# The inversion's two tables made by VectorE in the layout that TensorE streams

### Which function is being tuned?

```python
def _L0_ffn_ref(x, router_w, wg, wu, wd):
    E, K, CF = 8, 2, 1.25
    xf = x.reshape(-1, D)
    capacity = max(1, int(CF * N / E))
    probs = jax.nn.softmax(xf @ router_w.T, axis=-1)
    topw, topi = jax.lax.top_k(probs, K)
    ...
    order = jnp.lexsort((-fw, fe))
    se, sw, st = (fe[order], fw[order], ft[order])
    ...
    disp = jnp.zeros((E, capacity + 1, D), x.dtype).at[se, pos].set(xf[st])
    disp = disp[:, :capacity]
    g = jnp.einsum('ecd,edf->ecf', disp, wg)
    u = jnp.einsum('ecd,edf->ecf', disp, wu)
    eo = jnp.einsum('ecf,efd->ecd', jax.nn.silu(g) * u, wd)
    ...

x = x + 0.5 * _L0_ffn_ref(_layernorm(x), ...)
x = x + _L0_attn_ref(_layernorm(x), ...)
x = x + 0.5 * _L0_ffn_ref(_layernorm(x), ...)
```

### Which lines change?

VectorE now writes `is_hi` with the pair outer and the column innermost, from a small new table `high` (the numbers 0 to 79), and writes the product with the tile's number straight into the first half of `at_hi`. `hi` and `tile_1`, one value per pair, are therefore read with one value held over the 80 innermost elements, where before the 16 innermost elements were neighbours in every operand. ScalarE's second instruction is gone; its first now reads `is_hi` in order. VectorE no longer waits for ScalarE. `is_lo` is as it was, and so are the matmuls.

```diff
+        wide, high = sb("wide", [P, P, G], BF16), sb("high", [P, COLS], BF16)
+        is_lo = [sb(f"is_lo{u}", [P, P, G], BF16) for u in range(2)]
+        is_hi = [sb(f"is_hi{u}", [P, G, COLS], BF16) for u in range(2)]
         at_hi = [sb(f"at_hi{u}", [P, G, 2 * COLS], BF16) for u in range(2)]
...
             done(v.tensor_copy(wide[:, :, :], c("column").unsqueeze(2).to_broadcast([P, P, G])))
+            done(v.tensor_copy(high[:, :], c("column")[:, 0:COLS]))
...
-                over = lambda x, count: x.unsqueeze(1).to_broadcast([P, count, G])
+                each = lambda x: x.unsqueeze(2).to_broadcast([P, G, COLS])
                 need(v, placed, first + n - 1)
-                need(v, at_ready, first + n - 1)
-                v.tensor_tensor(is_hi[u][:, :, :], wide[:, 0:COLS, :], over(hi[:, k, t0:t0 + G], COLS), ALU.is_equal).then_inc(hot_ready, 1)
-                v.tensor_tensor(is_lo[u][:, :, :], wide[:, :, :], over(lo[:, k, t0:t0 + G], P), ALU.is_equal)
+                v.tensor_tensor(is_hi[u][:, :, :], high[:, :].unsqueeze(1).to_broadcast([P, G, COLS]), each(hi[:, k, t0:t0 + G]), ALU.is_equal).then_inc(hot_ready, 1)
+                v.tensor_tensor(is_lo[u][:, :, :], wide[:, :, :], lo[:, k, t0:t0 + G].unsqueeze(1).to_broadcast([P, P, G]), ALU.is_equal)
                 v.wait_ge(hot_ready, 2 * (first + n) + 1)
-                v.tensor_tensor(hi_tile[u][:, :, :], is_hi[u][:, :, :], over(tile_1[:, t0:t0 + G], COLS), ALU.mult).then_inc(hot_ready, 1)
+                v.tensor_tensor(at_hi[u][:, :, 0:COLS], is_hi[u][:, :, :], each(tile_1[:, t0:t0 + G]), ALU.mult).then_inc(hot_ready, 1)
...
-                turned = lambda x: x[n % 2][:, :, :].rearrange("p c g -> p g c")
-                nc.scalar.activation(at_hi[n % 2][:, :, COLS:], turned(is_hi), ACT.Copy, scale=c("place_1"))
-                nc.scalar.wait_ge(hot_ready, 2 * (first + n) + 2)
-                nc.scalar.activation(at_hi[n % 2][:, :, 0:COLS], turned(hi_tile), ACT.Copy).then_inc(at_ready, 1)
+                nc.scalar.activation(at_hi[n % 2][:, :, COLS:], is_hi[n % 2][:, :, :], ACT.Copy, scale=c("place_1")).then_inc(at_ready, 1)
```

More of the change, by code:

```diff
@@ L463, in invert @@
         lo, hi, tile_1 = sb("lo", [P, TOPK, TILES], BF16), sb("hi", [P, TOPK, TILES], BF16), sb("tile_1", [P, TILES], BF16)
-        wide = sb("wide", [P, P, G], BF16)
-        is_lo, is_hi, hi_tile = ([sb(f"{n}{u}", [P, w, G], BF16) for u in range(2)] for n, w in (("is_lo", P), ("is_hi", COLS), ("hi_tile", COLS)))
+        wide, high = sb("wide", [P, P, G], BF16), sb("high", [P, COLS], BF16)
+        is_lo = [sb(f"is_lo{u}", [P, P, G], BF16) for u in range(2)]
+        is_hi = [sb(f"is_hi{u}", [P, G, COLS], BF16) for u in range(2)]
         at_hi = [sb(f"at_hi{u}", [P, G, 2 * COLS], BF16) for u in range(2)]
```

### What did one profiled run look like?

How to read it: one execution, slowest core, us unless ns; L and a number is a source line. 1 busy time by engine, 2 the same in 40 slices (tenths; PEclk the granted TensorE clock), 3 DMA queues, 4 the chain that set the end, 5 groups by cost and what they waited for, 6 DMA issues and landing times. The chain is left out here.

```text
span 3473.8 us, 93417 instructions
## 1 busy us (share of the span) xinstructions
PE 3088.7 (89%) x38298; PEld 2697.6 (78%) x38300; DVE 2409.5 (69%) x5265; ACT 1410.1 (41%) x2992; POOL 1661.0 (48%) x1800
## 2 busy tenths in 40 slices
PE   8449999999956999999999999999884499999998
PEld 8339999999934777777777777777663499999998
DVE  6756666666448888888888888887646566666664
ACT  2053333333323455555554554554440533333333
POOL 2115555555266565565555555654212145555552
PEclk9999999999967999999999999999995599999999
DMA  6602222222100000000000000000001022232221
GB/s 205 179 25 65 67 68 68 67 68 56 25 22 9 18 19 19 19 19 19 18 21 18 19 19 19 16 13 13 14 17 43 25 67 67 67 68 67 68 56 24
DMA packets 122631, 154.42 MB, mean 44 GB/s; under 512 B 27873, under 2 KB 108385, under 8 KB 122081
## 3 DMA queue, kind: packets, MB, share of 16 engines
q1 hardware_dynamic: 82608, 97.03, 8.9%
q0 software_dynamic: 30720, 42.62, 7.5%
q10 hardware_dynamic: 8880, 8.79, 0.7%
HBM read 101.34 MB, written 55.45 MB: 45 GB/s over the span
## 5 line engine op out<-in xcount | busy, mean ns | idle before, releaser
L683 DVE TENSOR_TENSOR act_low<-th,act 128x512 fp32r<-128x512 f32 x320 | 392.7, 1227 | 223.6 <-ACT act L660 223.6
L660 ACT ACTIVATE act<-th 128x512 fp32r<-128x512 f32 x320 | 202.3, 632 | 631.8 <-DVE th L680 631.8
L583 PE MATMUL bank<-dT,wg 128*128 128x256 f32 x1280 | 368.7, 288 | 3.0 <-DVE dT_low L667 3.0
L583 PE MATMUL bank<-wd,act 128*128 128x256 f32 x1280 | 360.5, 282 | 2.1 <-DVE act_low L683 1.8
L583 PE MATMUL bank<-dT,wu_low 128*128 128x256 f32 x1280 | 361.6, 282 | 0.0
L583 PE MATMUL bank<-dT_low,wu 128*128 128x256 f32 x1280 | 361.1, 282 | 0.0
L583 PE MATMUL bank<-dT_low,wg 128*128 128x256 f32 x1280 | 361.1, 282 | 0.0
L583 PE MATMUL bank<-dT,wu 128*128 128x256 f32 x1280 | 360.7, 282 | 0.0
L583 PE MATMUL bank<-dT,wg_low 128*128 128x256 f32 x1280 | 360.6, 282 | 0.0
L583 PE MATMUL bank<-wd_low,act 128*128 128x256 f32 x1280 | 360.4, 282 | 0.0
L583 PE MATMUL bank<-wd,act_low 128*128 128x256 f32 x1280 | 359.4, 281 | 0.0
(11 more groups left out here) (269 smaller groups left out, 8730.2 us busy)
## 6 DMA issues: line engine op xcount, KB each, us to landing
stage<-in_wg SPq DMA_DIRECT2D x16, 1024.0 KB, 4.9
stage<-in_wu SPq DMA_DIRECT2D x16, 1024.0 KB, 5.0
stage<-in_wd SPq DMA_DIRECT2D x16, 1024.0 KB, 5.4
x<-in_x SPq DMA_DIRECT2D x16, 512.0 KB, 5.4
tmp_xn<-xn ACTq DMA_DIRECT2D x16, 512.0 KB, 6.0
x<-tmp_x SPq DMA_DIRECT2D x64, 128.0 KB, 2.1
out<-x SPq DMA_DIRECT2D x64, 128.0 KB, 1.7
tmp_xn<-xn SPq DMA_DIRECT2D x64, 128.0 KB, 1.9
```

Source lines behind the costliest of these rows:

```text
L583: m = nc.tensor.matmul(out, left[x].bitcast(F32R), right[y].bitcast(F32R), start=first and n == 0, stop=last and n == 2)
L660: nc.scalar.activation(act_[par][0][:, 2 * r:2 * r + 2, :].rearrange("p f w -> p (f w)").bitcast(F32R), th[q][:, :], ACT.Copy).then_inc(ac ...
L683: v.tensor_tensor(rest.bitcast(F32R), th[q][:, :], lead, ALU.subtract).then_inc(act_ready, 1)
```

### How fast was the old version?

| | before |
|---|---|
| time, median of 3 runs | 3478.57 us (3476.78 to 3479.32) |
| time of the profiled execution | 3475.64 us |
| span of the profiled execution | 3473.8 us |
| TensorE matmul busy | 3088.7 us (89%) |
| VectorE busy | 2409.5 us (69%) |
| ScalarE busy | 1410.1 us (41%) |
| GpSimd busy | 1661.0 us (48%) |
| inversion of the first layer, first `is_hi` to `none` | 189.92 to 233.74 us |
| inversion of the second layer, last matmuls to `none` | 2748.77 to 2751.14 us |

### What happened to the run time?

Faster: a run takes 0.53% less time than it did.

The changed kernel takes 3459.89 us (median of 5 runs, 3457.62 to 3463.41) against 3478.57 us before (median of 5, 3476.07 to 3481.24). The ratio is 0.9947, with a 95% interval of 0.9932 to 0.9961: 18.7 us less, or 0.5%.

The account below looks back on a forecast made before the run. ScalarE bounds the inversion before, VectorE after: a step of 1.5 + 1.2 + 1.5 less 0.25, 3.95 us. An inversion, 0.2 + 8 x 3.95 + 2.4, sheds 9.5 us, two 19 us: 3459 us, 3450 to 3465.

Parts of the forecast that it names:

- Who bounds the stage: Inversion: ScalarE bounds it before, eight steps of 2.73 + 2.48 us; after the change VectorE becomes the bound.
- What frees ScalarE: Inversion, ScalarE: one instruction goes, the other reads in order; it then takes well under 2 us a step.
- The price of the held operand: Inversion, VectorE's is_hi and product: slower rate, 0.15 + 1280 x 1.06 ns = 1.5 us each.
- The sum: Each inversion: a step of 3.95 us, about 34.3 us in all, 9.5 less than before; two save 19 us.
- What comes off the end: Inversion, alone between the choice and the experts: all that it sheds comes off the end, twice.
- A held operand at the double rate: Inversion, VectorE: a step is 2.65 us and the kernel ends near 3438 us; no separate chance given.
- one at 2.8 us an operation: Inversion, VectorE, twice the slower rate: a step of 6.5 us, about 3500 us; slower had 0.01.
- From where on the change would lose: Inversion, VectorE: the kernel would end slower if the held operand cost over 2.6 us an operation; slower had 0.01.

### Why was the prediction right?

The main cause of the outcome: before, ScalarE set the pace of the inversion, with two instructions of 2.73 and 2.5 us in each of 8 steps, because it read the tables turned round (16 elements apart). Read in order, the same instruction takes 1.36 us. VectorE then sets the pace with 3.94 us a step, where ScalarE had set 5.06 us, and each of the two inversions takes 34.05 instead of 43.8 us.

- **Who bounds the stage.** Foreseen: ScalarE before, VectorE after. Right: after the change VectorE idles nowhere in the stage until the last matmuls, ScalarE waits 2.58 us a step and TensorE 1.59 us.
- **What frees ScalarE.** Foreseen only as "well under 2 us" for the instruction that is left, without a row behind it, and out of two edits together. It took 1.36 us. The runs separate them. With the layout changed and both ScalarE instructions kept, the kernel took 3461.5 us (ratio 0.9953, interval 0.9936 to 0.9969), 16 us less than before; ScalarE's 1.27 + 1.36 us hid behind VectorE. Removing the second instruction on top saved 1.37 us an inversion by the traces. With the removal alone, VectorE writing the product turned round, that write took 5.73 us, the step 7.43 us and the kernel 1.1% longer than before. The layout carries the gain, and taking the instruction from ScalarE pays only together with it.
- **The price of the held operand.** `hi` and the tile's number, one value per pair, are now held over the 80 innermost elements. Foreseen: 1.5 us instead of 0.82 us for each of two operations, from 0.5 ns an element for bf16 and 1.06 ns for float32. Measured: 1.48 us. That the held operand is the reason was expected without a row of such an operation; for the product it is shown by the kernel in which the tile's numbers were spread out beforehand, where the product took 0.82 us and the still held `is_hi` 1.48 us, and the kernel 3453.5 us. The Trainium skill, "VectorE: DVE Perf Modes", "What auto-detection actually checks", asks of a two-source operation at double rate that every tensor is 16-bit with step ±1. By that rule an operand that stands still loses the double rate, and the traces agree in both directions: 0.82 us where all operands advance, 1.48 us where one does not.
- **The sum.** Foreseen: a step of 3.95 us, 34.3 us from the first `is_hi`'s old place to `none` (its terms, 0.2 + 8 x 3.95 + 2.4, make 34.2 us), 9.5 us less, twice. Measured: 3.94 us, 34.05 us plus 0.18 us for the copy of `high`, 9.6 us less, twice, and a median lower by 18.7 us. The forecast was 3459 us, the median 3459.89 us.
- **What comes off the end.** Foreseen: all of it, since the inversion stands alone between the choice of the slots and the experts. Right: from the second inversion's `none` to the last instruction it was 722.66 us before and 722.52 us after. The 2.47 ms between the inversions varied from 2473.6 to 2480.9 us over five traces of the same work, and these few microseconds, which no run ties to the change, are why the two profiled spans differ by 15.3 us only.
- **The rival ways.** A held operand at the double rate (3438 us) and one at 2.8 us an operation (3500 us) were both excluded by the measured 1.48 us.
- **From where on the change would lose.** Foreseen: from over 2.6 us an operation. This was wrong, though the forecast did not rest on it. With x us for each of the two operations a step is 2x + 0.95 us (`is_lo` at 1.2 us less 0.25 us of overlaps), and 0.2 + 8 steps + 2.4 reaches the old 43.8 us at x = 2.1 us already. At 2.6 us each inversion would have taken 8 us more than before.

### What carries over to other kernels?

When two engines pass a table and one has to turn it round, price the turn at each place it could stand: here it cost ScalarE 1.3 us a table as a far-apart read, VectorE 4.9 us as a far-apart write, and 0.66 us an operation as a held operand with everything else in order. The held innermost operand was the smallest of the three, and where it is constant it can be bought off by spreading it ahead of time: that took a further 6.4 us off the kernel, with 2.25 us lost where the spreading on GpSimd held up VectorE. And where an engine's instruction is hidden behind a slower neighbour, removing it shows only at the last step: look for what made the bounding engine's instructions long before counting them.

### What did the runs show that was not expected?

VectorE's cost of writing bf16 160 elements apart: 5.73 us for 1280 elements against 0.82 us in order, with the same inputs. ScalarE's cost of reading 16 elements apart is far smaller: 2.73 against 1.36 us. The two differ in engine, in direction and in distance, and no run here separates these. The Trainium skill, "SBUF — State Buffer", "Door 1: The DMA port swizzle", says that consecutive accesses that leave a line of 16 bytes pay a penalty, 8 bf16 elements being the free distance. Both accesses here go beyond that distance and both were slower, which agrees in direction; no run here varied the distance.

GpSimd held up VectorE in the kernel where GpSimd spreads out the tile's numbers ahead of the first inversion. While it spread 5120 elements (4.45 us), a VectorE operation of 0.69 us took 2.94 us, and the operation just before it, which reads one of its two inputs from PSUM (`bank`), kept its 0.69 us beside the same GpSimd instruction. The Trainium skill, "SBUF — State Buffer", "SBUF: two separate sides", says that a VectorE operation with two SBUF inputs and a GpSimd operation that reads SBUF take a shared pair of ports in turn, the second waiting for the first. The trace agrees: the VectorE operation ended 0.54 us after GpSimd's (179.21 and 178.67 us). The other order shows too. GpSimd has one small operation in the first inversion's stretch; here it is before the change, after it, and in the kernel where VectorE writes the product turned round:

```profile
231.49 0.25 POOL L570 TENSOR_SCALAR decay<-decay 128x8 f32<-128x8 f32 x1 [55.45 <-ACT decay L568]
...
220.83 0.98 POOL L568 TENSOR_SCALAR decay<-decay 128x8 f32<-128x8 f32 x1 [44.68 <-ACT decay L566]
...
245.57 3.43 POOL L568 TENSOR_SCALAR decay<-decay 128x8 f32<-128x8 f32 x1 [71.36 <-ACT decay L566]
```

The first met an idle VectorE. The other two began while VectorE's product ran (220.22 to 221.70 and 243.64 to 249.40 us) and ended about with it, at 221.81 and 249.00 us.
